# Where the key tiles with a bias stand in the step order of a causal attention kernel with an expert layer

## The chip, the cores and the metric

The kernel runs on one core of a Trainium2 chip. Its time is the device time of the whole program in microseconds (us), median of several runs. The engines of a core work side by side and meet only at semaphores: TensorE (PE) multiplies matrices and writes to PSUM, VectorE (DVE) and ScalarE (ACT) read PSUM and SBUF, GpSimd (POOL) does small work and indirect copies, SyncE (SP) issues most of the DMAs.

## The reference

One block on 2048 tokens of width 128: layer norm, then a causal attention of 16 heads with 8 columns each and a relative bias, then a top-2 expert layer on the same normed tokens. The result is `x + s * silu(moe)`. Cut to what matters here:

```python
sim = einsum('bhid,bhjd->bhij', q, k)
sim = sim + transpose(rel_emb[bucket(i - j)], (2, 0, 1)) * SCALE
sim = sim + where(j > i, -inf, 0)
attn = softmax(sim); out = einsum('bhij,bhjd->bhid', attn, v)
s = out @ Wo.T + bo
g = silu(moe(xn)); x = x + s * g
```

Buckets of distances from 128 on are all the same one. The kernel subtracts that value everywhere (softmax doesn't feel it), so only scores within 128 tokens of the diagonal get an addition.

## The kernel before

**Steps.** The 16 heads go in 4 groups of 4 heads, `g` = 0 to 3. Queries go in 4 chunks `c` of 512 tokens, keys in tiles `j` of 128 tokens. A *step* is one pair (c, j) for the 4 heads of a group. A group has 4 + 8 + 12 + 16 = 40 steps, so the kernel has 160. This text writes step g/u for step u of group g. `interleaved(c)` (lines 55 to 65) gives the order of the key tiles in chunk c, and `STEPS` (line 69) strings the four chunks together: chunk 2 holds u = 12 to 23, chunk 3 u = 24 to 39.

**Far and near.** A tile with j < 4c - 1 is *far*: all 512 queries of the chunk see it and no bias is added. The other five are *near*. Near tile j = 4c - 1 has 512 columns and an addition 128 wide. j = 4c has 512 columns and an addition 256 wide. Then come 384 and 256 columns with additions 256 wide, and 128 columns with one 128 wide.

**One step.** PE computes the scores of four heads in two pairs (`pe_scores`, line 488, matmuls L496). Each pair has two PSUM banks of its own, so the scores of a pair in step u+1 can start only when ACT has taken the exponential of the same pair in step u (`probs_ready`, L493). In a near step DVE first adds the bias in PSUM, head by head, four additions (`dve_bias`, line 861, L870), and ACT waits for them (L710). In a far step ACT waits for the scores only. ACT takes one exponential per pair (`act_step`, L716). PE then does, in program order: the scores of step u, the extra work of the step (`pe_between`), and the product of probabilities and values of step u-1 (`pe_pv`, L483).

**DVE's order in a step.** The bias comes first, then `dve_between` (line 1085) in the order it is written: the hidden layer of an expert tile (L876, L881), its scaling (L899), the copy of a finished chunk's output (L845), row maxima of a window for the next group (L811), the routing, the norm of a turned output (L852 to L857), the centring (L886 to L890), the mixing of the expert output (L908, L912), its gating (L920 to L927), the final result (L934, L939). DVE's queue is in order, so what stands behind an instruction that waits, waits too.

**Extra work by step.** It is fixed by tables of step numbers:
- Expert tiles, 48 of them: up-projection on PE (L535) at overall steps 30, 32, ... 124, that is at even u from step 0/30 to step 3/4, and the down-projection (L545) three steps later, at odd u. The tanh is on ACT (L785) in the up step, the hidden layer on DVE in the step after it, the centring in the down step, POOL's reciprocal root of the variance (L1249, L1252) behind it, and the scaling with that root in the step after.
- Windows: PE products L445 and DVE maxima L811 at u = 17, 19, 21, 23, 25, 26, 29, 31 in groups 0 to 2. They share one PSUM bank (`misc_ps`) with the turning of a finished chunk's output (L469), which stands at u = 14 for chunk 1 and u = 26 for chunk 2, behind that step's window.
- The copy of a finished chunk (L845) stands at u = 12 and u = 24. It waits for the last product of the chunk, which PE does at the end of that same step.
- Group 0 only: key blocks on DVE at step 12 (L978), the last shift at step 13 (L830 on DVE, L461 on PE, L838 on DVE), then eight operations of the routing at step 13 (L1056 to L1072).
- Group 3 only: after the last expert tile POOL gathers rows (L1397). DVE mixes a chunk at u = 14, 21, 25, 29, ACT takes a tanh (L797) in the step after each, and DVE gates in the step after that. The output projection stands at u = 32 to 37 (PE L508, L516; ACT L721; DVE L934, L939).

**Order before in chunks 2 and 3.** One far tile, then near and far in turn until the near ones run out, then the rest of the far ones.

Of the kernel before, what the change touches and what calls it, by code (L numbers as in the profile page):

```python
# [54 lines left out]
def interleaved(c):  # L55

    far = [j for j in range(QC * (c + 1)) if j < QC * c - 1]
    near = [j for j in range(QC * (c + 1)) if j >= QC * c - 1]  # L60
    order, far = far[:1], far[1:]
    while far or near:
        order += far[:1] + near[:1]
        far, near = far[1:], near[1:]
    return order


ORDER = list(range(C))
STEPS = [(c, j) for c in ORDER for j in interleaved(c)]
FIRST_STEP = [min(u for u, (c, _) in enumerate(STEPS) if c == k) for k in range(C)]  # L70
LAST_STEP = [max(u for u, (c, _) in enumerate(STEPS) if c == k) for k in range(C)]
# [1547 lines left out]
```

## Time and profile before

| | us |
|---|---|
| median of 3 runs (451.60 to 457.14) | 455.58 |
| the profiled execution, its own time | 455.59 |
| its span in the profile | 453.70 |
| PE busy | 411.8 (91%) |
| ACT busy | 317.7 (70%) |
| DVE busy | 282.8 (62%) |
| POOL busy | 113.1 (25%) |

The span is what the profiler saw of the program; 1.89 us of the execution's time lie around it. PE's busy time counts pipelined matmuls, so a busy PE isn't one at its peak. The profile also tells the clock that was granted to PE: 1.00 is 2.4 GHz and 0.50 is 1.2 GHz.

### The profile page before, as it was taken

Reading aid. Unit: us, or ns where it says so; the run is one execution under the profiler, and the core shown is the slowest. Engines: PE = TensorE matmul, PEld = TensorE weight load, DVE = VectorE, ACT = ScalarE, POOL = GpSimd, SP = SyncE. Lnnn points to the kernel's source line nnn. Section 1 sums busy time; section 2 is a strip of 40 time slices with the busy share of each in tenths; the row PEclk is TensorE's granted clock in tenths of the full one; section 3 lists DMA queues with packets and bytes.
Section 4 is the critical chain, followed back from the end, with each engine's and each line's share of the span. In section 5 each row is a group of like instructions: output and inputs, shape, how many; then the busy total and the mean of one; then the engine's idle time right before and its main releaser. Section 6 shows DMA issues by size and latency. Waiting matters only on the chain.

```text
span 453.7 us, 8412 instructions
## 1 busy us (share of the span) xinstructions
PE 411.8 (91%) x2855; PEld 177.4 (39%) x2858; DVE 282.8 (62%) x947; ACT 317.7 (70%) x432; POOL 113.1 (25%) x185
## 2 busy tenths in 40 slices
PE   8779797989999999999999999999999988988983
PEld 3323331223455454545544545454454521121322
DVE  4766665444638686765738776766756866467523
ACT  2869654877776777676776867776777778688770
POOL 4220067760011111110111111111111247771000
PEclk9989998999999999999999999999999999699995
DMA  5465279751144964433344884342443001110011
GB/s 153 122 245 190 72 208 283 211 205 46 46 138 156 266 197 138 139 113 109 126 134 152 232 223 161 106 145 88 135 144 110 21 25 52 50 51 19 23 48 30
DMA packets 38501, 58.00 MB, mean 128 GB/s; under 512 B 5362, under 2 KB 28338, under 8 KB 38450
## 3 DMA queue, kind: packets, MB, share of 16 engines
q1 hardware_dynamic: 35488, 52.94, 38.2%
q0 software_dynamic: 2112, 4.21, 3.2%
q8 instruction: 25, 0.41, 0.4%
q10 hardware_dynamic: 852, 0.24, 0.3%
q14 instruction: 24, 0.20, 0.1%
HBM read 43.66 MB, written 13.66 MB: 126 GB/s over the span
## 4 chain that ended last, share of the span: by engine, by line
PE 63%; ACT 15%; DVE 13%; issue 4%; POOL 2%; DMA 2%; DVEq 0%; ACTq 0%; POOLq 0%
PE ps L483 22%; PE ps L496 21%; ACT work L716 13%; PE ps L535 9%; DVE ps L870 4%; PE ps L545 3%; PE ps L469 1%; DVE row_max L811 1%; PE ps L525 1%; PE ps L576 1%; PE ps L516 1%; POOL xnT L1397 1%; PE ps L445 1%; DVE o_sb L845 1%; PE ps L563 1%
## 5 line engine op out<-in xcount | busy, mean ns | idle before, releaser
L716 ACT ACTIVATE work<-ps 128x1024 f32<-128x1024 f32 (+3 forms) x320 | 271.8, 895 | 107.9 <-DVE ps L870 71.5
L496 PE MATMUL ps<-aug 73*128 73x512 bf16 (+3 forms) x640 | 158.4, 357 | 18.4 <-ACT work L716 16.4
L483 PE MATMUL ps<-work,v_aug 128*9 128x512 f32 (+3 forms) x1280 | 151.0, 544 | 0.4 <-ACT work L716 0.4
L870 DVE TENSOR_TENSOR ps<-ps,bias_pm 128x256 f32<-128x256 f32 (+1 forms) x304 | 95.0, 376 | 35.3 <-PE ps L496 34.8
L496 PEld LDWEIGHTS ps<-aug 73*128 73x128 bf16 x640 | 43.7, 98 | 184.1 <-ACT work L716 148.9
L1249 POOL TENSOR_SCALAR y_eps<-y_mv 128x1 f32<-128x1 f32 x48 | 10.7, 223 | 218.7 <-DVE y_mv L888 218.7
L535 PE MATMUL ps<-work 128*128 128x128 f32 x384 | 51.0, 276 | 0.0
L535 PEld LDWEIGHTS ps<-work 128*128 128x128 f32 x384 | 48.4, 192 | 4.0 <-issue 1.0
L1387 POOL DMA_INDIRECT slots_in<-xn,slot_i x32 | 32.0, 1000 | 29.9 <-DVE slot_i L1053 20.5
L876 DVE SCALAR_TENSOR_TENSOR work<-work,ps 128x256 f32<-128x256 f32 x48 | 20.0, 417 | 28.4 <-ACT work L785 28.4
L483 PEld LDWEIGHTS ps<-work,v_aug 128*9 128x9 f32 x1280 | 19.0, 88 | 33.1 <-issue 15.5
L811 DVE TENSOR_REDUCE row_max<-ps 128x8 f32<-128x512 f32 x32 | 22.1, 690 | 15.2 <-PE ps L445 14.8
L1252 POOL TENSOR_TENSOR y_rstd<-y_eps,neg_half 128x1 f32<-128x1 f32 x48 | 27.3, 569 | 8.9 <-POOL y_eps L1249 8.9
L845 DVE COPY o_sb<-ps 128x512 f32<-128x512 f32 x16 | 11.1, 691 | 21.7 <-PE ps L483 21.5
L886 DVE BATCH_NORM_STATS2 y_st<-ps 128x6 f32<-128x128 f32 x48 | 14.1, 294 | 15.8 <-PE ps L545 15.8
L899 DVE SCALAR_TENSOR_TENSOR work<-y_centred,y_rstd,work 128x128 f32<-128x128 f32 x48 | 16.5, 345 | 10.9 <-POOL y_rstd L1252 10.7
L785 ACT ACTIVATE work<-ps 128x256 f32<-128x256 f32 x48 | 18.6, 387 | 2.1 <-PE ps L535 2.0
L890 DVE SCALAR_TENSOR_TENSOR y_centred<-ps,y_mv,work 128x128 f32<-128x128 f32 x48 | 16.8, 351 | 1.7
L1397 POOL DMA_INDIRECT xnT<-slots_out,slot_i x16 | 15.7, 983 | 8.2 <-issue 4.6
L1397 POOL DMA_INDIRECT xn<-slots_out,slot_i x16 | 15.7, 980 | 4.9 <-issue 4.9
L545 PE MATMUL ps<-work,other_hidden 128*128 128x128 f32 x96 | 14.9, 277 | 0.0
L545 PE MATMUL ps<-work 128*128 128x128 f32 x96 | 14.8, 276 | 0.0
(131 smaller groups left out, 291.0 us busy)
## 6 DMA issues: line engine op xcount, KB each, us to landing
work<-in_experts SPq DMA_DIRECT2D x48, 512.0 KB, 3.5
aug<-parts_dram SPq DMA_DIRECT2D x32, 288.0 KB
slots_in<-bias_pm SPq DMA_DIRECT2D x4, 768.0 KB, 7.3
work<-slots_in SPq DMA_DIRECT2D x12, 256.0 KB, 2.9
slots_out<-work SPq DMA_DIRECT2D x48, 64.0 KB, 1.7
parts_dram<-work SPq DMA_DIRECT2D x12, 192.0 KB
bias_pm<-bias_dram SPq DMA_DIRECT2D x4, 512.0 KB, 6.5
x_sb<-in_x SPq DMA_DIRECT2D x4, 256.0 KB, 4.7
```

Of the source, the lines that this page charges most:

```text
L483: last = nc.tensor.matmul(out_ps[h * COLS:h * COLS + VW, col:CH], v[:, j, h, :], prob[buf][:, h, 0:n], start=(u in FIRST_STEP), stop=(u in ...
L496: nc.tensor.matmul(pair_ps[pair][:, i, 0:n], aug[b][0:ROWS, 1, j // QC, h, j % QC * P:(j % QC + 1) * P], aug[b][0:ROWS, 0, c, h, CH - n:CH ...
L535: last = nc.tensor.matmul(up_ps[:, f * P:(f + 1) * P], expert_w[s % WB][:, f * P:(f + 1) * P], slot_xT[:, s % TB, :], start=True, stop=True)
L545: last = nc.tensor.matmul(down_ps, hidden[s % 2][:, f * P:(f + 1) * P], expert_w[s % WB][:, 2 * FF + f * D:2 * FF + (f + 1) * D], start=(f ...
L716: nc.scalar.activation(prob[buf][:, 2 * pair:2 * pair + 2, 0:n], pair_ps[pair][:, :, 0:n], ACT.Exp).then_inc(s["probs_ready"], 1)
L785: nc.scalar.activation(gate, up_ps[:, 0:FF], ACT.Tanh, scale=0.5).then_inc(gate_ready, 1)
L811: nc.vector.reduce_max(row_max[:, c, :, t:t + WT].rearrange("p h t -> p t h"), misc_ps.rearrange("p (t h k) -> p t h k", t=WT, h=GH), AX.X ...
L870: nc.vector.tensor_tensor(view, view, bias_pm[:, bass.ds(head + h, 1), first:first + n].rearrange("p h n -> p (h n)"), ALU.add).then_inc(s ...
L876: steps.did(nc.vector.scalar_tensor_tensor(out=gate, in0=gate, scalar=1.0, in1=up_ps[:, 0:FF], op0=ALU.add, op1=ALU.mult))
L1252: nc.gpsimd.tensor_tensor(y_rstd[:, s % 2:s % 2 + 1], y_eps[:, :], neg_half[:, 0:1], ALU.pow).then_inc(y_rstd_ready, 1)
L1387: pool.indirect_dma_start(out=slots_in[:, :], out_offset=bass.IndirectOffsetOnAxis(ap=slot_i[:, k, t:t + 1], axis=0), in_=xn[:, t, :], in_ ...
L1397: pool.indirect_dma_start(out=chosen[k][:, t, :], out_offset=None, in_=slots_out[:, :], in_offset=bass.IndirectOffsetOnAxis(ap=slot_i[:, k ...
```

## The change

`interleaved(c)` gets a second rule for chunks 2 and 3: the five near tiles go to places spread evenly over the chunk, and far tiles fill the rest. Chunks 0 and 1 stay as they are. Nothing else is edited. Every table of step numbers stays, so the extra work keeps its places while near and far tiles move under it.

```diff
     near = [j for j in range(QC * (c + 1)) if j >= QC * c - 1]
+    if c >= 2:
+        total = len(far) + len(near)
+        at = {(2 * i + 1) * total // (2 * len(near)) for i in range(len(near))}
+        far, near = iter(far), iter(near)
+        return [next(near if u in at else far) for u in range(total)]
     order, far = far[:1], far[1:]
```

The near tiles, in their old sequence, stand at these u:

| | before | now |
|---|---|---|
| chunk 2 | 14, 16, 18, 20, 22 | 13, 15, 18, 20, 22 |
| chunk 3 | 26, 28, 30, 32, 34 | 25, 28, 32, 35, 38 |

The first near tile of a chunk (512 columns, 128 wide addition) so goes from u = 14 to 13 and from 26 to 25, the second (256 wide) in chunk 2 from 16 to 15. The last three of chunk 3 (384, 256 and 128 columns) go to 32, 35 and 38.

DVE in steps 0/12 to 0/14, before. L978 makes the key blocks in step 12, L830 to L1072 are the shift and the routing of step 13, and L870 is the near tile's bias.

```order
L978 TENSOR_TENSOR key_blocks<-work,head_sb 128x768
L830 TENSOR_SCALAR neg_max<-row_max 128x16
L838 CAST first_shift_p<-ps 16x128
L1056 TENSOR_TENSOR routing<-start_e,iota_sb 128x768
L1060 TENSOR_REDUCE wrow_f<-routing 128x48
L1062 TENSOR_SCALAR wrow_f<-wrow_f 128x48
L1064 TENSOR_SCALAR wrow_f<-wrow_f,part_sb 128x48
L1066 CAST wrow_i<-wrow_f 128x48
L1068 TENSOR_SCALAR e2p<-e 128x16
L1070 RECIPROCAL weight<-e2p 128x16
L1072 TENSOR_TENSOR weight<-weight,e 128x16
L870 TENSOR_TENSOR ps<-ps,bias_pm 128x128 x4
```

The same place of the changed kernel, whose lines are numbered five higher (L875 is the bias).

```order
L983 TENSOR_TENSOR key_blocks<-work,head_sb 128x768
L875 TENSOR_TENSOR ps<-ps,bias_pm 128x128 x4
L835 TENSOR_SCALAR neg_max<-row_max 128x16
L843 CAST first_shift_p<-ps 16x128
L1061 TENSOR_TENSOR routing<-start_e,iota_sb 128x768
L1065 TENSOR_REDUCE wrow_f<-routing 128x48
L1067 TENSOR_SCALAR wrow_f<-wrow_f 128x48
L1069 TENSOR_SCALAR wrow_f<-wrow_f,part_sb 128x48
L1071 CAST wrow_i<-wrow_f 128x48
L1073 TENSOR_SCALAR e2p<-e 128x16
L1075 RECIPROCAL weight<-e2p 128x16
L1077 TENSOR_TENSOR weight<-weight,e 128x16
```

The four additions move from behind the routing to ahead of the shift.

DVE in steps 1/25 and 1/26 (2/25 and 2/26 read the same), before. L845 is the copy of chunk 2's output, L876 and L881 the hidden layer, L811 a window's maxima, L886 to L890 the centring, L899 the scaling that waits for POOL's root.

```order
L845 COPY o_sb<-ps 128x512
L876 SCALAR_TENSOR_TENSOR work<-work,ps 128x256
L881 SCALAR_TENSOR_TENSOR other_hidden<-work,ps 128x256
L811 TENSOR_REDUCE row_max<-ps 128x2x4
L886 BN_STATS y_st<-ps 128x6
L888 BN_AGGR y_mv<-y_st 128x2
L890 SCALAR_TENSOR_TENSOR y_centred<-ps,y_mv,work 128x128
L870 TENSOR_TENSOR ps<-ps,bias_pm 128x128 x4
L899 SCALAR_TENSOR_TENSOR work<-y_centred,y_rstd,work 128x128
L811 TENSOR_REDUCE row_max<-ps 128x2x4
```

The same place of the changed kernel.

```order
L850 COPY o_sb<-ps 128x512
L875 TENSOR_TENSOR ps<-ps,bias_pm 128x128 x4
L881 SCALAR_TENSOR_TENSOR work<-work,ps 128x256
L886 SCALAR_TENSOR_TENSOR other_hidden<-work,ps 128x256
L816 TENSOR_REDUCE row_max<-ps 128x2x4
L891 BN_STATS y_st<-ps 128x6
L893 BN_AGGR y_mv<-y_st 128x2
L895 SCALAR_TENSOR_TENSOR y_centred<-ps,y_mv,work 128x128
L904 SCALAR_TENSOR_TENSOR work<-y_centred,y_rstd,work 128x128
L816 TENSOR_REDUCE row_max<-ps 128x2x4
```

The additions now stand right behind the copy, and nothing stands between the centring and the scaling.

## Rows read from the trace of the kernel before

**Rows 1.** The page's part 1: busy us, share of the span, instructions.

```profile
PE 411.8 (91%) x2855; PEld 177.4 (39%) x2858; DVE 282.8 (62%) x947; ACT 317.7 (70%) x432; POOL 113.1 (25%) x185
```

**Rows 2.** Windows: stretch, length, PE busy (count), granted clock, DMA share, GB/s.

```profile
124.00:228.00 104.00, 101.18 (x760) 1.00 0.50 154
75.40:78.80 3.40, 3.40 (x13) 0.50 1.00 322
386.00:392.80 6.80, 6.80 (x24) 0.50 0.18 48
```

**Rows 3.** Waits in 120 to 340 us: who for whom, total, times, longest.

```profile
ACT work L716 <- DVE ps L870: 36.0, 39, 1.6
...
PE ps L496 <- ACT work L716: 2.8, 10, 0.4
...
PE ps L469 <- DVE row_max L811: 2.2, 2, 1.1
```

**Rows 4.** Timeline of steps 0/12 to 0/18: start, length, engine, operation, idle before.

```profile
67.29 0.95 DVE L978 TENSOR_TENSOR key_blocks<-work,head_sb 128x768 bf16<-128x768 bf16 x1
...
68.42 0.27 PE L461 MATMUL ps<-ident_sb,neg_max 128*16 128x128 f32 x1 [0.81 <-issue]
...
69.25 0.96 DVE L1056 TENSOR_TENSOR routing<-start_e,iota_sb 128x768 f32<-128x768 f32 x1 [0.25 <-DVE first_shift_p L838]
...
72.42 0.89 DVE L870 TENSOR_TENSOR ps<-ps,bias_pm 128x128 f32<-128x128 f32 x4
...
73.58 0.48 DVE L857 TENSOR_TENSOR o_all<-ps,l_rcp 128x32 f32<-128x32 f32 x4
...
74.02 0.60 PE L496 MATMUL ps<-aug 73*128 73x512 bf16 x2 [1.97 <-ACT work L716]
...
82.60 0.82 PE L496 MATMUL ps<-aug 73*128 73x384 bf16 x4
```

**Rows 5.** Timeline of steps 1/13 to 1/16.

```profile
168.13 0.69 DVE L845 COPY o_sb<-ps 128x512 f32<-128x512 f32 x1 [0.52 <-PE ps L483]
...
170.38 1.08 PE L496 MATMUL ps<-aug 73*128 73x512 bf16 x4
...
173.70 1.04 PE L496 MATMUL ps<-aug 73*128 73x512 bf16 x4
...
176.09 1.04 PE L496 MATMUL ps<-aug 73*128 73x512 bf16 x4
176.52 1.43 DVE L870 TENSOR_TENSOR ps<-ps,bias_pm 128x256 f32<-128x256 f32 x4 [0.40 <-PE ps L496]
...
177.32 1.94 ACT L716 ACTIVATE work<-ps 128x1024 f32<-128x1024 f32 x2 [1.04 <-DVE ps L870]
```

**Rows 6.** Timeline of step 1/26.

```profile
202.37 0.95 DVE L870 TENSOR_TENSOR ps<-ps,bias_pm 128x128 f32<-128x128 f32 x4
202.57 0.57 POOL L1252 TENSOR_TENSOR y_rstd<-y_eps,neg_half 128x1 f32<-128x1 f32 x1 [0.18 <-POOL y_eps L1249]
...
203.23 0.34 DVE L899 SCALAR_TENSOR_TENSOR work<-y_centred,y_rstd,work 128x128 f32<-128x128 f32 x1
203.49 0.69 DVE L811 TENSOR_REDUCE row_max<-ps 128x8 f32<-128x512 f32 x1
204.32 0.63 PE L469 MATMUL ps<-ident_sb,o_sb 128*128 128x128 f32 x4 [1.12 <-DVE row_max L811]
```

**Rows 7.** Timeline of steps 3/15 to 3/17.

```profile
381.14 0.98 DVE L908 TENSOR_SCALAR xn<-xn,weight 128x128 f32<-128x128 f32 x4 [0.89 <-DMA xn<-slots_out,slot_i]
...
382.15 1.14 DVE L912 SCALAR_TENSOR_TENSOR xnT<-xnT,weight,xn 128x128 f32<-128x128 f32 x4
...
385.07 0.60 PE L496 MATMUL ps<-aug 73*128 73x512 bf16 x2 [1.34 <-ACT work L716]
```

**Rows 8.** Timeline of step 3/30 and of the last product.

```profile
416.39 0.82 PE L496 MATMUL ps<-aug 73*128 73x384 bf16 x4
...
440.39 1.05 PE L483 MATMUL ps<-work,v_aug 128*9 128x512 f32 x8 [0.36 <-ACT work L716]
```

## The prediction, on record before the changed kernel ran

> **What bounds the kernel now.** Start with the page's busy times: PE 411.8 us of a span of 453.7, ACT 317.7, DVE 282.8 [rows 1]. PE is the bound where it's full, so the next view is PE's busy time by stretch. From 124 to 228 us, where expert tiles run beside attention, PE is busy 101.18 of 104 us [rows 2]. In the waits from 120 to 340 us ACT waits 36.0 us for DVE's additions, 39 times, but PE's scores wait for ACT only 2.8 us in all, and the turning of the output for DVE's maxima 2.2 us in two waits [rows 3]. So a near step makes ACT late, and PE hardly feels it: in groups 1 and 2 there is almost nothing that a better order can win. Last comes the timeline of the places where PE stood: 1.97 us before step 0/15 [rows 4], 1.12 us at 1/26, the same again at 2/26 [rows 3, 6], and 1.34 us before 3/17 [rows 7]. Behind two of these waits PE's clock fell from 1.00 to 0.50 (2.4 to 1.2 GHz): from 75.4 to 78.8 us behind the 1.97 us, and from 386.0 to 392.8 behind the 1.34 us [rows 2]. Behind the waits of 1.12 us it stayed at 1.00.
>
> **What the change moves.** No instruction is added or removed; additions and short steps move. I count place by place what the new neighbours do, in times of the profiled execution (its own time is 455.59 us, the median 455.58, so the sum holds for both).
>
> *Group 0, steps 12 to 18.* Before, the additions of step 14 stand behind the routing. They start at 72.42, 3.17 us after the routing's first operation at 69.25, and that makes the wait of 1.97 us [rows 4]. Now they stand in step 13 ahead of the shift, and start when the key blocks end, at 68.24 (67.29 + 0.95) [rows 4]. Four narrow additions take 0.95 us [rows 6], to 69.2. The shift's product on PE goes from 68.42 [rows 4] to about 69.4, so step 14 starts 1.0 us later. The routing ends at 73.4, but step 14 is far and nothing waits for it there. The output norm took 0.75 us (from the additions' end at 73.31 to 74.06) [rows 4] and now ends at 74.2. The wide additions of step 15 take 1.43 us [rows 5], to 75.6. The exponentials behind them end at 76.9, and PE waits about 1.0 and 0.4 us in step 16. That brings step 18 to 80.8, where it was at 82.60 [rows 4]: **-1.8**. Bounds: 0, if the longer wait before the shift's product (0.81 + 1.0 us) brings the half clock that the old wait brought, and -3.0, if the 1.97 us go whole and 1.0 us of the stretch at half clock with them.
>
> *Groups 1 and 2, steps 13 to 16.* Near tiles go from even u, where the up-projection gives cover, to odd u, where a step takes 2.39 us (173.70 to 176.09) [rows 5]. In a wide near step the first addition starts 0.43 us after the scores, the first exponential 1.23 us after them, and the last one ends 3.17 us after (176.09 to 177.32 + 1.94) [rows 5]. The next step's second pair wants to start its scores about 0.43 us into that step, 2.8 us after. So it comes 0.4 us late behind step 15. At step 13 the additions are narrow but stand behind the copy, which ends at 168.82, 0.83 us after the scores started (170.38 - 2.39) [rows 5]. Half of 0.95 us and two exponentials more give an end at 3.3 us: 0.5 late. Together 0.9 us a group, **+1.8**. Bounds: 0, as if PE felt none of it, and 1.6 a group, with the copy's whole 0.83 us and the 0.4 on top twice.
>
> *Steps 25 and 26 of groups 0 to 2.* Before, the additions of step 26 lie between the centring and the scaling, and cover POOL's root, for which the scaling waits. The root ends at 203.14, the scaling starts at 203.23, the maxima at 203.49, the turning at 204.32 [rows 6]. Now the additions stand behind the copy of step 25, so that hidden layer, maxima, centring and root all come 0.95 us later. With them gone from behind the centring nothing is won back, since the scaling was at the root's heels already: root 204.1, scaling 204.2, maxima 204.45, turning 205.25. **+0.9** each in groups 1 and 2, **+1.8**, and PE's wait grows from 1.12 us to about 1.8. In group 0 no expert tile runs yet; there only the late exponentials of step 25 push the window and the turning, **+0.7**. Bounds for each of the three: -0.3 (the maxima come right behind the window's product) and +1.3.
>
> *Group 3, steps 13 to 18.* The mixing of chunk 0 waits for POOL's gather until 381.14 and ends at 383.29 [rows 7]. No step order makes it earlier. Before, step 15 was far, ACT and PE went through it while DVE mixed, and the additions behind the mixing were those of step 16. Now step 15 is near, and its additions are the ones behind the mixing. They begin at 383.3, the first exponential 0.8 us later [rows 5], and it ends at 385.05. PE stopped at 383.73 before (385.07 - 1.34) [rows 7], with the scores of step 16 out. Now it stops one far step of some 2 us earlier, at 381.7, and stands 3.3 us. At 385.05 it begins step 16, where it began step 17 before. A far step is 1.04 us of scores and 1.05 of products [rows 5, 8], 2.1 us, or 4.2 at 0.50. Steps 16 and 17 are now both far, with no addition to wait for, and give a part back. I take **+2.3**, near the full clock's value; bounds +1.0 and +4.2.
>
> *Group 3, steps 25 to 39.* Step 26 loses its additions behind a mixing, step 25 gets them behind the copy: **+0.1**. From the scores of step 30 to the last product it took 24.0 us (416.39 to 440.39) [rows 8]. With the three short steps at 32, 35, 38, PE has least to do just ahead of the last full exponentials, for which the last product waited 0.36 us already [rows 8], and the copies of the projection on ACT stand behind full exponentials instead of short ones: **+0.7**, bounds -0.7 and +1.5. Steps 28 to 39 of groups 0 to 2 get no term: at 32 and 38 the up-projection covers the wait, at 35 the exponentials are short; without that cover each costs the 0.4 us above.
>
> Sum: -1.8 + 1.8 + 1.8 + 0.7 + 2.3 + 0.1 + 0.7 = +5.6, so 455.6 + 5.6 = **461.2 us**, 1.2% slower.
>
> **Rivals.**
> *More half clock.* The new waits of 1.8 us at 1/26 and 2/26 and of 3.3 us before 3/16 are longer than the 1.34 us behind which the clock fell. If it falls behind the two in groups 1 and 2, where PE is full, 3.4 us at 0.50 [rows 2] cost 1.7 each: 461.2 + 3.4 = 464.6, and with as much again in group 3, 466.3. Against it: PE is busier around 1/26 than it was around 3/17. It decides where a wait falls among busy stretches, which no row here settles. The Trainium skill, page "TensorE: Matmul & The Clock Gate", section "A second HAM failure mode: psum-queue depth-cycling", says that frequent small idle gaps between groups of matmuls can make the clock swing. By that rule this rival is the forecast; the stretch at 1.00 from 124 to 228 us, with PE idle 2.8 us in small pieces [rows 2], doesn't bear it out.
> *Cover everywhere.* PE did not feel 36.0 us of waits of ACT [rows 3]. If it doesn't feel the odd steps either, the steps 13 to 16 of groups 1 and 2 cost nothing (-1.8), group 3 stands at its lower bound (-1.3), and the turning is even in groups 1 and 2 (-1.8). That gives 461.2 - 4.9 = 456.3: no change.
> *Faster.* One mechanism, the routing that no longer stands ahead of the additions. At its bound it is -3.0, and it decides alone if cover holds everywhere else, in group 3's steps too: 455.6 - 3.0 = 452.6. Against it, the order of DVE puts the additions of 3/15 behind the mixing, which waits for a gather.
>
> **How the numbers follow.** The forecast has 0.50 (457.5 to 463.5), more half clock 0.22 (463.5 to 468), cover everywhere 0.20 (454 to 457.5), faster 0.08 (under 454). 8 times in 10 the time should lie between 454.5 and 466.5. Slower by over 2% is over 464.7: 0.12, the upper half of the clock rival. Faster by over 2% is under 446.5, which no bound reaches: 0.02. Within 2%, about what a measurement of this kernel can tell from no change: 0.86.
>
> **What would show it.** Group 0: the 1.97 us before step 15 gone, about 1.8 us before the shift's product, two small waits in step 16, no 0.50 near 75 to 79 us. Groups 1 and 2: PE waits for ACT of 0.3 to 0.6 us in steps 14 and 16, and 1.6 to 2.0 us before the turning at 26, with each group longer by 1 to 2.5 us from its step 0 to the next one's. Group 3: a wait of about 3.3 us before step 16. If that one is under 1.5 us, or groups 1 and 2 are no longer than before, the forecast is wrong. A clock of 0.50 between 130 and 360 us is the clock rival.

## The result and the profile after

| | before | changed |
|---|---|---|
| median, us | 455.45 of 4 runs (451.6 to 457.14) | 464.09 of 4 runs (463.2 to 465.02) |
| ratio, 95% interval (of the undisturbed runs, not of the medians) | | 1.0234 [1.0187, 1.0280] |
| profiled execution, its span | 455.59, 453.7 | 464.37, 462.6 |

The changed kernel is 8.6 us slower by the medians, where the forecast said 5.6. By the ratio it is some 10.6 us (0.0234 of some 454), and the interval reaches from under to over 2%. Measured once more beside a later set of runs of the kernel before, it took 464.99 us against 453.87, ratio 1.0263 [1.0219, 1.0307], so the forecast had about half of the loss. The time lies in the range, but beyond the forecast's own part of it (457.5 to 463.5): it is in that of the rival *more half clock*.

The page's part 1 of the changed kernel, the counterpart of [rows 1], says that the work is the same. Only the span around it grew.

```profile
PE 413.9 (89%) x2855; PEld 179.8 (39%) x2858; DVE 282.2 (61%) x947; ACT 317.7 (69%) x432; POOL 113.2 (24%) x185
```

The windows view has the columns of [rows 2] with all engines: stretch, length, busy us (count) of PE, weight loads, DVE, ACT and POOL, granted clock, DMA share, GB/s.

```profile
124.00:228.00 104.00, 99.99 (x739) 51.12 (x737) 70.31 (x230) 72.79 (x101) 15.00 (x38) 0.98 0.49 149
206.00:209.40 3.40, 3.19 (x16) 2.65 (x20) 0.89 (x7) 0.36 (x1) 0.00 (x0) 0.50 0.49 172
315.20:318.60 3.40, 3.40 (x20) 2.16 (x18) 1.41 (x8) 0.38 (x1) 0.00 (x0) 0.50 0.52 165
393.70:397.10 3.40, 3.40 (x13) 0.56 (x12) 2.08 (x3) 2.26 (x3) 2.79 (x3) 0.51 0.20 58
75.40:78.80 3.40, 2.03 (x16) 0.29 (x12) 1.44 (x6) 2.59 (x3) 2.48 (x4) 1.00 1.00 313
```

Two stretches at half clock are new, at 206.0 and 315.2 us, at the turning of step 26 in groups 1 and 2. One is gone, at 75.4. In group 3 it is 3.4 us where it was 6.8. Before also had 3.4 us at half clock from 54.9 us on, in step 0/8, which the changed kernel has not, though nothing is edited there. Both are at half clock again behind the end of group 3, from 444.0 and from 451.8 us on.

Waits from 120 to 345 us, against [rows 3]: ACT waits 2.2 us more for the additions, PE's scores 0.6 us more for ACT, and the turning 3.3 us in place of 2.2.

```profile
ACT work L721 <- DVE ps L875: 38.2, 39, 1.7
...
PE ps L501 <- ACT work L721: 3.4, 14, 0.4
PE ps L474 <- DVE row_max L816: 3.3, 2, 1.6
```

Steps 0/12 to 0/16 and 0/28, timeline, against [rows 4]. The shift's product waits 1.60 us (0.81 before), the four scores of step 15 (at 74.21) wait for nothing, and step 16 has a wait of 1.06 us and one of 0.31. The last row is the turning of the expert rows in step 0/28, which waits for a load.

```profile
68.72 0.95 DVE L983 TENSOR_TENSOR key_blocks<-work,head_sb 128x768 bf16<-128x768 bf16 x1
...
69.59 0.89 DVE L875 TENSOR_TENSOR ps<-ps,bias_pm 128x128 f32<-128x128 f32 x4
...
70.65 0.27 PE L466 MATMUL ps<-ident_sb,neg_max 128*16 128x128 f32 x1 [1.60 <-issue]
...
71.48 0.96 DVE L1061 TENSOR_TENSOR routing<-start_e,iota_sb 128x768 f32<-128x768 f32 x1 [0.25 <-DVE first_shift_p L843]
...
74.21 1.04 PE L501 MATMUL ps<-aug 73*128 73x512 bf16 x4
...
77.29 0.60 PE L501 MATMUL ps<-aug 73*128 73x512 bf16 x2 [1.06 <-ACT work L721]
...
106.48 0.65 PE L530 MATMUL ps<-ident_sb,work 128*128 128x128 f32 x4 [0.86 <-DMA work<-slots_in]
```

Steps 1/14 and 1/16, against [rows 5]: the second pair of scores comes late twice.

```profile
171.69 0.61 PE L501 MATMUL ps<-aug 73*128 73x512 bf16 x2 [0.26 <-ACT work L721]
...
177.75 0.60 PE L501 MATMUL ps<-aug 73*128 73x512 bf16 x2 [0.22 <-ACT work L721]
```

Step 1/26, against [rows 6]. DVE's order is the one shown with the change: centring, POOL's root, scaling with 0.82 us of idle time ahead of it, maxima, and PE's turning 1.65 us late. Its four matmuls take 1.09 us where they took 0.63: this is the half clock.

```profile
203.94 0.35 DVE L895 SCALAR_TENSOR_TENSOR y_centred<-ps,y_mv,work 128x128 f32<-128x128 f32 x1
...
204.50 0.57 POOL L1257 TENSOR_TENSOR y_rstd<-y_eps,neg_half 128x1 f32<-128x1 f32 x1 [0.18 <-POOL y_eps L1254]
...
205.11 0.35 DVE L904 SCALAR_TENSOR_TENSOR work<-y_centred,y_rstd,work 128x128 f32<-128x128 f32 x1 [0.82 <-POOL y_rstd L1257]
205.38 0.69 DVE L816 TENSOR_REDUCE row_max<-ps 128x8 f32<-128x512 f32 x1
...
206.21 1.09 PE L474 MATMUL ps<-ident_sb,o_sb 128*128 128x128 f32 x4 [1.65 <-DVE row_max L816]
```

Step 3/16, against [rows 7]: the additions of step 15 stand behind the mixing, and PE waits 3.40 us.

```profile
389.36 1.14 DVE L917 SCALAR_TENSOR_TENSOR xnT<-xnT,weight,xn 128x128 f32<-128x128 f32 x4
...
390.42 1.42 DVE L875 TENSOR_TENSOR ps<-ps,bias_pm 128x256 f32<-128x256 f32 x4
...
391.21 1.94 ACT L721 ACTIVATE work<-ps 128x1024 f32<-128x1024 f32 x2 [4.25 <-DVE ps L875]
...
392.29 0.60 PE L501 MATMUL ps<-aug 73*128 73x512 bf16 x2 [3.40 <-ACT work L721]
```

The last product of group 3, against [rows 8]: it waits 1.26 us where it waited 0.36.

```profile
449.48 1.05 PE L488 MATMUL ps<-work,v_aug 128*9 128x512 f32 x8 [1.26 <-ACT work L721]
```

### Where the 8.85 us of the span are

The start of a step is the start of its first scores in the timeline. The table has how much longer than before each stretch is in the profiled executions, in us. "Again" is the second profile of the changed kernel; the other columns are experiments, which come below.

```
stretch            changed again  chunk2 chunk3 late3  maxima mix15  13,16  max+mix turns
to 0/12              1.44  -0.17   0.16   1.39   0.00  -0.49   0.02  -0.12  -0.22   0.12
0/12 to 0/25        -2.16  -2.16  -2.15   1.06   0.02  -2.15   0.64  -2.93  -2.15   0.31
0/25 to 0/28         0.62   0.62   0.00   0.62   0.00   0.62   0.62   0.62   0.62  -0.73
0/28                 1.07   1.00   0.50   0.00   0.00   1.06   0.00   3.02   0.91   0.56
0/29 to 1/0         -1.20  -1.19  -0.50  -0.67  -0.66  -1.20  -0.68  -0.77  -1.20  -0.53
1/0 to 1/12          0.41   0.41   0.01   0.40   0.41   0.41   0.40   0.39   0.41   0.01
1/12 to 1/25         0.97   0.86   1.48   0.00   0.58   0.71   1.11   0.38   1.30   0.70
1/25 to 1/27         2.23   2.34   0.00   0.75   0.00  -0.03   2.29   0.74  -0.03  -1.74
1/27 to 2/0         -0.13  -0.13   0.00  -0.13  -0.13  -0.13  -0.12  -0.14  -0.13   0.44
2/0 to 2/12          0.41   0.40   0.81   1.48   0.40   0.40   0.39   0.39   0.40   0.73
2/12 to 2/25         0.97   1.30   1.75   1.15   0.90   0.68   1.20   0.97   1.59   1.33
2/25 to 2/27         2.34   2.35   0.00   0.74   0.00  -0.03   2.13   2.35  -0.02  -1.74
2/27 to 3/0         -0.13  -0.13   0.00  -0.13  -0.13  -0.13   0.05  -0.14  -0.12   0.44
3/0 to 3/12          0.40   0.40   0.01   0.40   0.40   0.40   0.39   0.39   0.40   0.01
3/12 to 3/20         0.96   1.00   2.77  -1.56  -2.57   3.17  -3.02  -1.59  -3.01  -0.06
3/20 to 3/39         0.88   0.87  -0.01   0.91   0.57   0.91   0.87   0.95   0.89   0.06
from 3/39           -0.23  -0.27  -1.43   0.18   0.62  -0.08   1.02   0.14   0.63  -1.43
sum                  8.85   7.50   3.40   6.57   0.42   4.12   7.31   4.67   0.27  -1.54
```

The first row is not the change's: no instruction up to 0/12 moved, and the second profile has -0.17. The rest repeats from one profile of the changed kernel to the other to 0.1 us, except 2/12 to 2/25 (0.97 and 1.30), so the rows can be read as places. Not every number in them is of the edit: step 12 of groups 1 and 2 has an up-projection that waits for its weights in some profiles and not in others (see the end), and the clock behind a wait differs from profile to profile. The 3.4 us at half clock behind 1/26 and 2/26 repeat too (second profile):

```profile
204.80:208.20 3.40, 3.40 (x19) 1.93 (x17) 1.65 (x8) 0.38 (x1) 0.00 (x0) 0.50 0.45 155
314.00:317.40 3.40, 3.40 (x19) 1.90 (x17) 1.66 (x8) 0.38 (x1) 0.00 (x0) 0.50 0.47 155
```

Beside the places, every execution has a span and a mean granted clock. Their product is a rough estimate of the span that the execution would have had at full clock with its waits, and the rest of what the half clock took. Means over the executions, in us, with standard errors of 0.4 to 1.5 on both:

| kernel | executions | span | clock | span x clock | rest |
|---|---|---|---|---|---|
| before | 20 | 451.5 | 0.982 | 443.3 | 8.2 |
| changed, first set | 4 | 462.3 | 0.967 | 446.9 | 15.4 |
| changed, again | 6 | 462.9 | 0.967 | 447.7 | 15.2 |

By this split some 4 us of the loss are waits and order, and 7 us clock. That is an estimate and not shown, as a us more of the rest need not be a us more of time: over the changed kernel's first four executions the rest goes from 12.0 to 18.5 us and the span stays between 461.4 and 463.1. The single profile of before (span 453.7 at 0.971, rest 13.2) had more half clock than that kernel has on average, and both profiles of the changed kernel (0.974, rest 12.0) less. So the profiles place only the 3.1 us of clock behind two turnings, and where the remainder of the 7 us lies stays open.

### The profile page after: what moved, and what is told of

It reads as the page before. It is cut to its first block, busy times and chain, and to the rows that moved or that the text cites. A ratio compares the mean times of both kernels' runs of the same rounds, so it can differ in the third digit from the quotient of the medians.

```text
span 462.6 us, 8412 instructions
## 1 busy us (share of the span) xinstructions
PE 413.9 (89%) x2855; PEld 179.8 (39%) x2858; DVE 282.2 (61%) x947; ACT 317.7 (69%) x432; POOL 113.2 (24%) x185
## 4 chain that ended last, share of the span: by engine, by line
PE 58%; ACT 13%; DVE 11%; POOL 9%; issue 6%; DMA 2%; DVEq 0%; POOLq 0%; ACTq 0%
PE ps L488 19%; PE ps L501 18%; ACT work L721 11%; PE ps L540 9%; POOL slots_in L1392 7%; DVE ps L875 4%; PE ps L550 3%; PE ps L587 2%; PE ps L474 2%; DVE o_sb L850 1%; PE ps L521 1%; PE ps L530 1%; DVE row_max L816 1%; PE ps L568 1%; POOL xnT L1402 1%
## 5 line engine op out<-in xcount | busy, mean ns | idle before, releaser
L488 PE MATMUL ps<-work,v_aug 128*9 128x512 f32 (+3 forms) x1280 | 149.3, 539 | 1.3 <-ACT work L721 1.3
L875 DVE TENSOR_TENSOR ps<-ps,bias_pm 128x256 f32<-128x256 f32 (+1 forms) x304 | 94.7, 376 | 32.5 <-PE ps L501 32.1
L540 PE MATMUL ps<-work 128*128 128x128 f32 x384 | 52.8, 282 | 0.1
L540 PEld LDWEIGHTS ps<-work 128*128 128x128 f32 x384 | 50.2, 197 | 4.9 <-issue 1.6
L881 DVE SCALAR_TENSOR_TENSOR work<-work,ps 128x256 f32<-128x256 f32 x48 | 20.0, 417 | 24.0 <-ACT work L790 24.0
L850 DVE COPY o_sb<-ps 128x512 f32<-128x512 f32 x16 | 11.1, 692 | 22.1 <-PE ps L488 22.1
L474 PE MATMUL ps<-ident_sb,o_sb 128*128 128x128 f32 x64 | 10.6, 290 | 5.9 <-DVE row_max L816 5.0
```

The source lines that it names most:

```text
L474: last = nc.tensor.transpose(misc_ps[:, t * P:(t + 1) * P], o_sb[ORDER.index(c) % 2][:, t * P:(t + 1) * P], ident_sb[:, :])
L488: last = nc.tensor.matmul(out_ps[h * COLS:h * COLS + VW, col:CH], v[:, j, h, :], prob[buf][:, h, 0:n], start=(u in FIRST_STEP), stop=(u in ...
L540: last = nc.tensor.matmul(up_ps[:, f * P:(f + 1) * P], expert_w[s % WB][:, f * P:(f + 1) * P], slot_xT[:, s % TB, :], start=True, stop=True)
L875: nc.vector.tensor_tensor(view, view, bias_pm[:, bass.ds(head + h, 1), first:first + n].rearrange("p h n -> p (h n)"), ALU.add).then_inc(s ...
L881: steps.did(nc.vector.scalar_tensor_tensor(out=gate, in0=gate, scalar=1.0, in1=up_ps[:, 0:FF], op0=ALU.add, op1=ALU.mult))
```

## The experiments

Ratios are against runs of the kernel before made on the same chip beside each set; its median there was 453.42 to 454.38 us. The expectations name kernels by labels: e1 is chunk 2 alone, e2 chunk 3 alone, e3 the late spread, e4 the maxima first, e5 the mixing at 15, e6 chunk 2 at 13 and 16, e7 the turning at 27, e8 the routing at 14, e9 both of these, e10 both repairs, e12 the turns alone.

### Chunk 2 alone, chunk 3 alone

```diff
-    if c >= 2:
+    if c == 2:     # the other kernel: c == 3
```

> Chunk 2 in the new order (near tiles at u = 13, 15, 18, 20, 22), chunk 3 in the old one. If the cost comes place by place, as the two traces show it: -2.2 us in steps 0/12 to 0/18, of which 1 us is lost again at step 0/28, where the turning of the first expert rows waits for the scatter; +1.0 in each of groups 1 and 2 (steps 13 to 17); +1.0 in group 3 (mixing). Sum +1.8, about 457.3. If the whole loss is the half clock behind step 26, nothing of it is left: 454 to 455.

> Chunk 3 in the new order (25, 28, 32, 35, 38), chunk 2 in the old one. Place by place: +0.6 at 0/25 to 0/27, +2.3 at 1/26 and 2/26 each (0.5 of wait, 1.7 of half clock), +0.25 from the late spacing and the start of the next group three times, +1 in group 3. Sum about +6.5, 462. If the loss came from chunk 2's odd steps, under 458. The clock at 0.50 behind 1/26 and 2/26 depends on where the waits fall; without it 458.6.

Measured: chunk 2 alone 459.35 us, 1.0119 [1.0067, 1.0171]; chunk 3 alone 459.93 us, 1.0122 [1.0069, 1.0175]. Each costs about half; expected were 457.3 and 458.6 to 462. The table shows which stretch belongs to which. Chunk 2's order makes the -2.15 of group 0, a part of the stretches 1/12 to 1/25 and 2/12 to 2/25, and the 3.40 us wait ahead of step 3/16. Of the 1.48 and 1.75 us there, steps 14 and 16 have 0.8 in each group. The others are in step 12, where PE waits 0.52 and 0.83 us for expert weights; chunk 3 alone has 1.15 us in 2/12 too, with chunk 2 as before. Chunk 3's order makes the turning late (0.75 and 0.74), 0.40 at the start of groups 1 and 3 (the 1.48 at 2/0 to 2/12 holds waits for weights as well), and 0.91 over 3/20 to 3/39. Its 1.06 us over 0/12 to 0/25 are no edit's: behind the same wait of 1.98 us ahead of 0/15 the clock was at 0.50 for 6.8 us, where it was 3.4 in before.

Chunk 3 alone has the full turning wait, and behind it the clock stays at 1.00:

```profile
207.86 0.63 PE L474 MATMUL ps<-ident_sb,o_sb 128*128 128x128 f32 x4 [1.65 <-DVE row_max L816]
```

Windows view of the same place:

```profile
206.00:212.00 6.00, 4.35 (x34) 2.51 (x36) 2.81 (x11) 2.77 (x5) 0.57 (x1) 1.00 0.31 98
```

So the late turning is worth 0.75 us a group at full clock and 2.1 to 2.35 with the clock fallen: the half clock adds 1.4 to 1.6 us. In chunk 2 alone, group 3 has 10.2 us at half clock from the last 0.6 us of the 3.40 us wait on, where the changed kernel has 3.4 behind the same wait:

```profile
387.11 1.95 PE L501 MATMUL ps<-aug 73*128 73x512 bf16 x4 [3.40 <-ACT work L721]
```

Windows view:

```profile
386.50:396.70 10.20, 9.59 (x36) 1.50 (x36) 3.67 (x8) 6.65 (x9) 7.76 (x9) 0.50 0.20 51
```

### Chunk 3 spread late

Chunk 2 as before. Chunk 3's near tiles keep u = 26 as the first and go to 26, 28, 32, 35 and 38.

```diff
-    if c >= 2:
+    if c == 3:
...
-        at = {(2 * i + 1) * total // (2 * len(near)) for i in range(len(near))}
+        at = {2, 4, 8, 11, 14}
```

> Only the late part of the change: chunk 3's near tiles at 26, 28, 32, 35, 38, all else as before. This prices the spreading itself without the move of the first tile to 25. Place by place: -0.1 to -1.2 in a group for the short steps, +0.4 at each group's start (a full step right before the next group's biased first one), +0.8 in group 3's projection steps: 455 to 457, no difference that shows. If the spread of the short steps is what costs, 459 or more.

Measured: 456.43 us, 1.0065 [1.0030, 1.0099]. The additions of step 26 are between the centring and the scaling again, and 1/25 to 1/27 costs nothing. The group starts cost 0.4 all the same, which puts that loss on the last part of chunk 3. It sits in step 0 of the next group, which is near: its second pair of scores waits 0.23 us for ACT, and the step takes 3.23 us where it took 2.84. That the near step at u = 38, one full step ahead, makes ACT late is the likely cause; no run moved that tile alone. In its profile the wait ahead of 3/17 is there as before and the clock does not fall behind it, where it was at 0.50 for 6.8 us in [rows 2]. That gives 2.6 us which no edit explains.

```profile
386.87 0.61 PE L501 MATMUL ps<-aug 73*128 73x512 bf16 x2 [1.33 <-ACT work L721]
```

Windows view, the stretch of [rows 2]:

```profile
386.00:392.80 6.80, 5.28 (x32) 1.04 (x36) 3.82 (x9) 5.89 (x7) 5.28 (x6) 1.00 0.20 49
```

### The changed kernel with the maxima ahead of the scaling

```diff
-            if at - 1 in DOWN_AT:
+            late_scale = at - 1 in DOWN_AT and u == 26 and g + 1 < G
+            if at - 1 in DOWN_AT and not late_scale:
                 dve_scale(DOWN_AT[at - 1])
...
+            if late_scale:
+                dve_scale(DOWN_AT[at - 1])
```

> The changed kernel with one swap on DVE: in step 26 the window's maxima stand ahead of the scaling that waits for POOL's root. If the root is what makes the turning late, PE's wait of 1.65 us at 1/26 and 2/26 falls to 0.8 to 1.0, the clock stays at 1.00 there, and 4.5 to 5 us go: about 459. If the copy and the additions ahead of them make it late, the wait stays at 1.6 and the time at 464.

Measured: 459.80 us, 1.0157 [1.0097, 1.0217], against 1.0234 and 1.0263 of the changed kernel. PE's wait falls from 1.65 to 0.88 us, both half-clock stretches go, and 1/25 to 1/27 and 2/25 to 2/27 fall from 2.23 and 2.34 to -0.03. One wait shortened by 0.77 us gave 2.3 us a group.

```profile
202.32 0.57 POOL L1260 TENSOR_TENSOR y_rstd<-y_eps,neg_half 128x1 f32<-128x1 f32 x1 [0.18 <-POOL y_eps L1257]
202.41 0.69 DVE L816 TENSOR_REDUCE row_max<-ps 128x8 f32<-128x512 f32 x1 [0.31 <-PE ps L450]
203.02 0.34 DVE L904 SCALAR_TENSOR_TENSOR work<-y_centred,y_rstd,work 128x128 f32<-128x128 f32 x1
203.25 0.63 PE L474 MATMUL ps<-ident_sb,o_sb 128*128 128x128 f32 x4 [0.88 <-DVE row_max L816]
```

Group 3, untouched by the edit, had 10.2 us at half clock in this profile and took 3.17 us over 3/12 to 3/20 where the changed kernel took 0.96.

### The changed kernel with the first mixing at step 15

```diff
-MIX_AT = {LATE + u: c for u, c in zip((14, 21, 25, 29), ORDER)}
+MIX_AT = {LATE + u: c for u, c in zip((15, 21, 25, 29), ORDER)}
```

> The changed kernel with the first mixing step of group 3 one step later, so that the biased key tile of step 15 is worked by VectorE ahead of the mixing and not behind it. Theory (the biased tile of step 15 stands in VectorE's queue behind the mixing, and so PE waits 3.40 us ahead of step 3/16): the wait goes or falls under 1.0 us, step 3/18 starts 1.5 to 3.4 us earlier against the changed kernel, and as the changed kernel gave back 2.4 of its 3.4 us by step 3/20, the whole gains only about 1 us: 463 us where the changed kernel takes 464.1. Rival (the wait is the bias additions' own time, wherever the mixing stands): the wait moves to step 3/17 or 3/18 at 2 to 3 us, no gain.

Measured: 460.68 us, 1.0143 [1.0068, 1.0218]. Expected were 463 us. The 3.40 us are 0.49 us, no wait over that follows up to 3/20, and 3/12 to 3/20 goes from 0.96 to -3.02. The wait was the order on DVE, not the additions' own time. 4 us gained in that stretch is more than expected, since no half clock is left in it. The profile is of the slowest of its four runs (462.82 us); the kernel with both repairs, below, has the same -3.01. Groups 1 and 2 are as in the changed kernel, late turning and half clock with them (2.29 and 2.13). Group 0 is not: behind the same 1.06 us wait ahead of 0/16 the clock fell here, for 6.8 us, and 0/12 to 0/25 stands at 0.64 where the changed kernel has -2.16.

```profile
78.10:84.90 6.80, 6.80 (x30) 1.42 (x26) 2.55 (x6) 3.45 (x5) 4.97 (x7) 0.50 0.97 315
```

### The changed kernel with chunk 2 at 13, 16, 18, 20, 22

```diff
         at = {(2 * i + 1) * total // (2 * len(near)) for i in range(len(near))}
+        at = {1, 4, 6, 8, 10} if c == 2 else at
```

> The changed kernel with chunk 2's biased tiles at steps 13, 16, 18, 20 and 22 in place of 13, 15, 18, 20 and 23: only the one that stands beside the routing and the mixing is moved. Theory (what chunk 2's spread costs is the place of its second biased tile): the wait ahead of step 3/16 falls from 3.40 us to 1.0 to 1.5 us and groups 1 and 2 lose 0.3 to 0.6 us each over steps 12 to 18 instead of 1.0; the sum is 1.5 to 3 us under the changed kernel, 461 to 462.5 us. Rival (chunk 2's cost in group 3 is all given back behind it whatever its wait): 3/20 stands within 0.5 us of where the changed kernel has it and the time is 463.5 to 464.5 us.

(The expectation gives the changed kernel's last near tile of chunk 2 as step 23; it is 22, in both kernels.) Measured: 459.45 us, 1.0131 [1.0073, 1.0190], some 5 us under the changed kernel, which is a larger gain than expected. The wait ahead of 3/16 is a 1.20 us wait ahead of 3/17. Group 0 gains 2.93 us at the routing, and loses 3.02 in step 0/28, where PE waits 1.69 us for the expert rows and the clock is at 0.50 for 3.4 us behind it. The clock fell behind 2/26 and not behind 1/26, at waits of 1.64 us both, so one profile holds both prices (2.35 and 0.74).

### The changed kernel again

No edit (e11).

> The changed kernel once more, beside the two others and the kernel before. Theory A (the half clock behind steps 1/26 and 2/26 follows from the 1.65 us wait there each time): its profile again shows 3.4 us at half clock behind both, and the time is 10 us above before. Theory B (the clock falls in some executions and not in others, as the 1.65 us wait stood without it in e2_chunk3_only and in group 1 of e6_chunk2_13_16): the waits of 1.65 us are there to 0.02 us, the half-clock stretches lie elsewhere, and step 3/0 stands nearer to before than the 6.84 us of the first profile by 1.7 us for each that is missing.

Measured: 464.99 us, ratio 1.0263 [1.0219, 1.0307]. Theory A held in this profile: the same wait, the same half clock behind both steps (the two windows rows above), and a time 11.1 us above before. It is no rule for that: chunk 3 alone has the same wait twice and no fall.

```profile
204.43 0.76 PE L474 MATMUL ps<-ident_sb,o_sb 128*128 128x128 f32 x4 [1.65 <-DVE row_max L816]
```

### The changed kernel with both repairs

The two edits above, maxima first and mixing at 15, together.

> The changed kernel with both repairs: window maxima ahead of the scaling in step 26 of groups 0 to 2, and the first mixing one step later in group 3. Theory (the changed kernel's loss is VectorE's work that comes to stand ahead of a biased tile at these places): no wait over 1.0 us ahead of steps 1/26, 2/26 and 3/16; e4_maxima_first gave -3.5 us against the changed kernel and e5_mix_at_15 -2.5 in the stretch 3/12 to 3/20 beyond what the changed kernel has: 456 to 458.5 us, still above before by the two losses in steps 12 to 18 of groups 1 and 2, three times 0.4 us at group starts and 0.7 us over chunk 3 in group 3. Rival (spreading loses all along, at half clock wherever it falls): 459 to 461 us.

Measured: 456.06 us, 1.0063 [1.0031, 1.0095]. Beside it the changed kernel took 464.99 and before 453.87, so two edits of DVE's order gave back 8.9 of 11.1 us. From step 0/12 to the end of group 3 no stretch at half clock is left in its profile:

```profile
60.00:440.00 380.00, 356.12 (x2579) 154.97 (x2579) 238.72 (x767) 279.23 (x369) 100.79 (x160) 1.00 0.41 127
```

And the timeline ahead of step 3/16:

```profile
383.91 0.60 PE L501 MATMUL ps<-aug 73*128 73x512 bf16 x2 [0.50 <-ACT work L721]
```

Over ten executions span times clock is 444.0 us and the rest 10.4. By that rough split, what is left against before is 0.7 us of waits and 2.2 of clock.

### The kernel before with its own waits taken out

Three kernels ask whether the waits in the old order could be had. The first turns chunk 2's output in step 27 in all groups, the second starts the last part of the routing in step 14, and the third is both, with the turning moved in groups 0 to 2 alone. The fourth has only that move.

```diff
+        out_turn = {u + (u == 26): c for u, c in out_turn.items()}
```

> The kernel before with chunk 2's output turn one step later, out of the step in which VectorE also takes the window maxima. Theory (PE waits for VectorE's scaling ahead of that turn, 0.88 to 1.12 us in groups 0 to 2): these three waits go, 453.5 minus 2.5 to 3.2 us, about 451 us. Rival (the wait moves to whatever follows, the exponentials of step 27): within 0.5 us of before.

```diff
-START_STEP, SLOT_STEP, ROW_STEP, FETCH_STEP = 7, 8, 13, 15
+START_STEP, SLOT_STEP, ROW_STEP, FETCH_STEP = 7, 8, 14, 15
```

> The kernel before with the last part of the routing one step later in group 0. Theory: the 1.97 us wait ahead of step 0/15 goes or halves and the half-clock stretch at 75.4 us with it, 2 to 3 us gained by step 0/18; but PE then comes to the expert rows earlier than GpSimd has them and waits there ahead of step 0/29, as in the changed kernel (0.86 us) and more, since the routing itself is a step later: 1 to 2.5 us of it is lost again. Net 0 to -1.5 us, 452 to 453.5 us. Rival (the rows do not bind): the whole 2 to 3 us stays.

> The kernel before with two moves together: the last part of the routing one step later in group 0, and chunk 2's output turn one step later in groups 0 to 2 (not in group 3, where e7_before_turn_27 paid 2.55 us ahead of step 3/29 for it). Theory (these waits are what bounds): against before the three turning waits of 0.88 to 1.12 us go, with -1.75 us each at steps 1/27 and 2/27, and the routing gives some 0.5 us net; group 3 is as before. Sum -3 to -4 us, ratio 0.991 to 0.994, about 450 us where before takes 453.8. Rival (what the waits free is lost again elsewhere: at the expert rows and the expert weights, or to a lower granted clock): span times granted clock falls by 3 us or more, but the time stands within 1.5 us of before.

```diff
-        OUT_TURN_AT = {g * NS + u: (g, c) for g in range(G) for u, c in out_turn.items()}
+        OUT_TURN_AT = {g * NS + u + (u == 26 and g + 1 < G): (g, c) for g in range(G) for u, c in out_turn.items()}
```

> The kernel before with one move alone: chunk 2's output turn one step later in groups 0 to 2. e9_before_two_moves had this and the later routing, and lost its 3.30 us of step 0/18 again at the expert rows (0/29 at -0.06). Theory (the routing move adds nothing, and the turns carry the gain): 0/18 as before, 0/29 within 0.5 us of before, 1/27 and 2/27 each -1.75 us, ratio 0.994 to 0.998 as e9_before_two_moves had 0.995. Rival (the routing carries it, as e8_before_routing_14 stood at 0.996 without any turn moved): ratio 0.999 to 1.002.

| kernel | us | ratio to before | span x clock | rest |
|---|---|---|---|---|
| turning at 27, all groups | 453.10 | 0.9997 [0.9955, 1.0039] | 440.0 | 11.8 |
| routing at 14 | 451.29 | 0.9963 [0.9922, 1.0005] | 442.1 | 7.9 |
| both, turning in groups 0 to 2 | 451.19 | 0.9950 [0.9916, 0.9984] | 440.8 | 8.5 |
| turning in groups 0 to 2 alone | 451.00 | 0.9940 [0.9909, 0.9972] | 440.5 | 8.7 |

The turning moved in all groups takes out the three waits (1/25 to 1/27 and 2/25 to 2/27 at -1.74 each), but in group 3 its moved output norm delays the additions of step 28, and PE waits there at a place that had 0.50 us. Behind it the clock falls. 3/20 to 3/39 is 3.59 us longer, and in the ratio nothing is left of an expected gain of 2.5 to 3.2 us.

```profile
414.42 1.95 PE L497 MATMUL ps<-aug 73*128 73x512 bf16 x4 [2.55 <-ACT work L717]
```

Windows view:

```profile
413.80:420.60 6.80, 6.18 (x24) 0.95 (x24) 3.50 (x13) 4.55 (x6) 0.00 (x0) 0.50 0.01 2
```

The routing at 14 frees 3.28 us over 0/12 to 0/25. PE then comes to the expert rows before they have landed. With the turning moved too, it waits 3.39 us there, and 3.98 us of the gain are gone by 0/29. The first row is step 0/28 of the routing alone, the second that of both.

```profile
103.88 0.66 PE L525 MATMUL ps<-ident_sb,work 128*128 128x128 f32 x4 [1.10 <-DMA work<-slots_in]
```

```profile
104.82 0.66 PE L525 MATMUL ps<-ident_sb,work 128*128 128x128 f32 x4 [3.39 <-DMA work<-slots_in]
```

So the rows' turning starts between 103.9 and 106.5 us in every profile where PE waits for the rows, whatever was gained ahead of it. The routing as one move has an interval that reaches 1, and beside the turns it adds nothing that shows: the turns alone are at 0.9940 and both at 0.9950, where 0.991 to 0.994 was expected. So of the two the turns' gain is the one that is clear of noise. By its ratio the version with them alone is 2.7 us under the kernel before; it is some 14 under the changed one, and has the lowest ratio of all that ran, though not clear of the two others. In it the turning waits for nothing:

```profile
206.31 0.60 PE L469 MATMUL ps<-ident_sb,o_sb 128*128 128x128 f32 x4
```

## Why the prediction was right or wrong

**Direction.** Right. That a step order which moves additions from even to odd steps costs more than it gains came out of the order on DVE, place by place, and each place named had its wait. The size was about half of what was measured.

**Group 0, steps 12 to 18 (-1.8).** -2.16 in both profiles, for the reasons given: 1.97 us gone, 1.60 ahead of the shift's product, 1.06 and 0.31 in step 16, clock at 1.00. (The kernel with the mixing at 15 has the same order there, the clock fallen and +0.64, beyond the term's bound of 0.) What the sum had not is the next bound: PE then waits 0.86 us for the expert rows in 0/28, which takes 1.07 us back. Steps 29 to 39 of group 0, given no term, win 1.20. With 0.62 for the turning the group stands at -1.67 and not at the forecast's -1.1.

**Groups 1 and 2, steps 13 to 16 (+0.9 each).** +0.97 and +0.97 from step 12 to 25. Steps 14 and 16 have 0.39 us of that each, where the waits are 0.26 and 0.22 us, under the 0.3 to 0.6 foreseen. Some 0.2 us more are in step 12, which the term did not mean and which varies with the expert weights. So the places were right and 0.8 is their price.

**Turning (+0.9, +0.9, +0.7).** Right at full clock, 0.75, 0.74 and 0.62, and the wait of 1.65 us lies inside the 1.6 to 2.0 foreseen. Wrong in the clock: +2.23 and +2.34 were measured, beyond the term's upper bound of +1.3, the row's whole surplus being the 3.4 us at 0.50. This is the step that failed: the full clock behind steps 1/26 and 2/26, as the forecast took it. The prediction put against that rival that PE is busier around 1/26 than around 3/17; the two profiles of the changed kernel have it fall there four times of four (chunk 3 alone none of two). By the rival's own working, 1.7 us for each, the sum would have been 464.6, and 464.09 was measured. That this is so near is partly luck: the group starts that it lacks and the group 3 that it has too dear nearly cancel. With the clock in it each of the groups 1 and 2 is 3.5 and 3.6 us longer, where 1 to 2.5 was foreseen.

**Group 3, steps 13 to 18 (+2.3).** The wait was 3.40 us where 3.3 was foreseen, but the net cost by 3/20 was 0.96 and 1.00, just under the lower bound. The term was mis-sized by what stood on the other side: before, 6.8 us at 0.50 lay in this stretch, now 3.4, which is worth 1.7 us. Chunk 2 alone and the maxima kernel have 10.2 us there and pay 2.77 and 3.17. The cost of this wait was thus never one number: 1.0 to 3.2 us, by the clock behind it. The clock of before is in it too: the late spread, with the old wait and no fall behind it, stands at -2.57.

**Steps 25 to 39 of group 3 (+0.1, +0.7).** 0.88 from 3/20 to 3/39 and -0.23 after it, sum 0.65 against 0.8. The last product waits 1.26 us, as reasoned.

**A term that was missing.** 0.40 us at the start of groups 1, 2 and 3, +1.2 in all. The forecast put steps 28 to 39 of groups 0 to 2 at nothing and did not look beyond the end of a group. Chunk 3's last near tile now lies at u = 38, one full step ahead of the next group's near step 0.

**The sum.** Against the forecast's terms: the clock behind two turnings +3.1 and their price at full clock -0.3, the group starts +1.2, group 3 -1.5, group 0 -0.6, small pieces of groups 1 and 2 -0.1. That makes 5.6 + 1.8 = 7.4, and with the 1.44 us up to step 0/12, which are not of the change, the 8.85 by which the spans differ.

**The rivals.** *More half clock* had 0.22 and was the case in groups 1 and 2; in group 3 it was less, not more. The page "TensorE: Matmul & The Clock Gate" of the Trainium skill, section "A second HAM failure mode: psum-queue depth-cycling", names frequent small idle gaps as what makes the clock swing. The profile with both repairs does not bear it out: 380 us at 1.00 to two decimals, with PE idle for 24 of them in many pieces, the longest 1.6. The rival came true by two single waits, and went when these were 0.88 us. *Cover everywhere* and *faster* are out: the odd steps cost 0.8 us a group, and group 0's gain stood beside the losses. The chance of 0.12 for slower by over 2% was too low, as it came from half of the clock rival only.

## What to carry to other kernels

In a kernel with an in-order vector queue, moving an operation is a change of what the instructions behind it wait with. Read the new order around each cross-engine hop (here centring, GpSimd's root, scaling): an operation that fills the hop is free up to the hop's length, and one moved ahead of it delays all behind it by up to its own length (0.95 us of additions made the turning's wait 0.53 us longer and the stretch 0.75). Then price each new wait twice, with TensorE's clock kept and with it fallen behind the wait, and keep both; here the second price was three times the first (2.3 against 0.75 us a turning), and two small edits of order that shortened these waits gave back 8.9 of 11.1 us. A gain ahead of a load that is paced by something else, here the expert rows, can be lost again at that load: of the 3.28 us that the routing at 14 freed, 1.0 was left at step 1/0.

## What the runs showed of the hardware that was not expected

- **The clock behind equal waits.** Behind a wait of 1.64 or 1.65 us of PE among busy stretches the clock fell in 7 of 10 cases over five profiles (the changed kernel twice, mixing at 15, chunk 2 at 13 and 16, chunk 3 alone). Behind waits of 0.88 to 1.12 us at the same steps it fell in none of 12 cases over six profiles. That is no limit for other places: it fell behind 1.06 us ahead of 0/16 in one of six profiles, behind 1.10 us in 0/28 (the routing at 14), and behind 1.20 to 1.41 us ahead of 3/17 in seven of eight. The profile of the mixing at 15, of that kernel's slowest run, holds two of the seven falls at the turning and the one ahead of 0/16. What decides stays open.
- **The length of the fall.** Behind the same wait of 3.40 or 3.42 us ahead of 3/16 the clock was at 0.50 for 3.4 us in two profiles and for 10.2 us in two others, with the same order of instructions around it. Behind the 1.33 or 1.34 us ahead of 3/17 it was 6.8 us in before, 3.4 in chunk 3 alone and none in the late spread, where 3/12 to 3/20 was 2.57 us shorter than before with no edit in it. So two single profiles can't be compared in such a stretch.
- **Late expert weights.** With the routing at 14, three up-projections in group 2 wait 1.08, 0.46 and 1.12 us. Nothing ahead of them on PE explains it and before had none; chunk 2 alone and chunk 3 alone had 2.25 us of the kind each and the turns alone 2.6, the changed kernel 0.1 and 0.4. The row names only the engine's own issue, but the loads themselves tell the cause: in that trace those for the three tiles were issued at 253.96, 257.68 and 263.83 us and landed 8.5 to 10.4 us later, each 0.09 us ahead of the product that waited. In before the loads of the first two took 6.2 and 7.6 us and landed in time. Why they take longer was not taken apart. The rows are of the routing at 14, the last two lines the times from issue to landing of such loads from 250 to 275 us, there and in before:

```profile
262.52 1.13 PE L535 MATMUL ps<-work 128*128 128x128 f32 x8 [1.08 <-issue]
...
268.15 1.13 PE L535 MATMUL ps<-work 128*128 128x128 f32 x8 [0.46 <-issue]
...
273.52 1.13 PE L535 MATMUL ps<-work 128*128 128x128 f32 x8 [1.12 <-issue]
```

```profile
DMA to landing us min/median/max: 3.8/9.0/10.4
DMA to landing us min/median/max: 3.4/4.8/7.6
```
